# VectorE evicts the turned normalised rows, and block 1's self-attention goes by turns

## The chip, the cores and the metric

One Trainium2 chip, 8 cores. Each core takes 4 of the 32 sequences through both blocks; nothing passes between cores, and the weights are the same for all. The metric is the device time of the slowest core in microseconds, the median of the runs. Everything is float32 (float32r where operands are split into a high and a low part).

## The reference

Two transformer blocks one after the other, on x (32 sequences x 100 rows x 256), a condition c (256) and a context (361 rows x 192):

```
# block 0, 16 heads of 16
mod = silu(c) @ W_ada + b_ada                 # six vectors: shift and scale, three times
x += attend(heads(h1 @ W_qkv)) @ W_proj       # h1 = ln(x) * (1 + scale) + shift
x += attend(h2 @ W_q, ctx @ W_k, ctx @ W_v) @ W_out      # ctx = context @ W_ctx + b_ctx
x += gelu(h3 @ W_fc1) @ W_fc2
# block 1, 16 heads of 64, rotary positions on queries and keys
x += attn(adaln(x), adaln(x)) ; x += attn(adaln(x), ln(context)) ; x += gelu(adaln(x) @ w1) @ w2
```

## The kernel before

**Stages.** Each block has, per sequence, a self-attention (100 keys), a cross-attention (361 keys) and an MLP. Attention is cut into 160 groups: 4 per sequence for a self-attention (4 heads in one group), 16 per sequence for a cross-attention (one head in one group). `Schedule.ORDER` (L265) lists the attentions in the order in which they run: block 0 self 0 to 3 (groups 0 to 15), block 0 cross 0, 1, 2 (16 to 63), block 1 self 0, 1 (64 to 71), block 0 cross 3 (72 to 87), block 1 cross 0 (88 to 103), block 1 self 2, 3 (104 to 111), block 1 cross 1, 2, 3 (112 to 159).

**A group.** TensorE makes the scores (`scores`, L1500, two groups at a time), VectorE the negative maximum (`maximum`, L1104), ScalarE the exponentials with their sum (L1059), TensorE turns the probabilities (`transposes`, L1541 and L1546), VectorE or ScalarE copies them from PSUM for two groups (`copy_turned`: L1112 on VectorE, L1069 on ScalarE; ACT_COPIES, L257, names the pairs that ScalarE copies), TensorE multiplies by the values (`values`, L1595). The scores of group n wait until the pair n-4 has been copied, as four PSUM banks hold scores.

**Dense steps.** Everything else is a step with a name kind/block/sequence/part, placed by hand in TIMETABLE (L132): a line `62:` lists the steps of slot 62. `a` stands for sequences 0 and 1 together, `b` for 2 and 3, `c` for 2 alone, `d` for 3 alone. The kinds that matter here: `st`, `nm` = statistics and normalised rows; `t` = the normalised rows turned by TensorE (L1398) and evicted from PSUM with scale and shift (L966, four instructions of 128x100 for two sequences, two for one); `q`, `k`, `v`, `q2`, `ck`, `cv`, `f1`, `f2` = projections, all matmuls of L1323; `r1`, `r2` = the inverted sums spread out on GpSimd (L837), turned and copied by `n1`, `n2`, which scale the features; `o1`, `o2` = output projections, added to x by L1257; `cs`, `ws`, `qs`, `ks`, `ct`, `cnm`, `cst` = splitting and normalising of context, weights, queries and keys; `hot` = one matmul on constants. In block 1 `q`, `k`, `q2`, `ck` get their rotary positions: ScalarE evicts (L892), VectorE multiplies and shuffles (L1182, L1184), GpSimd multiplies and adds (L820, L821).

**The order on each engine.** ENGINES (L100) says which engines take part in a step: L = TensorE, A = ScalarE, D = VectorE, P = GpSimd. Each engine walks the slots two at a time: first its work on the groups, then the steps of both slots. On TensorE that is scores of n and n+1, transposes of n-2 and n-1, the dense steps of slots n and n+1, values of n-4 and n-3. On VectorE and GpSimd a step that ScalarE also takes part in comes one slot later (L290), unless it carries a `!`. Each engine is strictly in order. There are three PSUM banks for dense steps, taken in turn (`free_bank`). Behind slot 159 there is no attention left but the last values, and slots only order the steps.

**The place of the change.** `("q", 1)` and `("k", 1)` come in four parts of two chunks each ("banks" 0 to 3). Heads are cut in two parts: groups 0 and 1 of a sequence read banks 0 and 1, groups 2 and 3 read banks 2 and 3. The scores of a block 1 self-attention wait for GpSimd (L1524):

```
banks = {h // 2 // PER_BANK for h in group_heads(L, kind, g)}
pe.wait_ge(pool_done, max(POOLS[rotated, 1, pair, bank] for rotated in "qk" for bank in banks))
```

Before, sequence 0's four groups come first, then sequence 1's, so the third group already needs banks 2 and 3 of both.

Of the kernel before, what the change touches and what calls it, by code (L numbers as in the profile page):

```python
# [1693 lines left out]
```

## Time and profile before

| what | us |
|---|---|
| median of 3 runs | 431.25 |
| the three runs | 430.26, 431.25, 477.68 |
| the profiled execution, device time | 432.07 |
| its span on the slowest core (core 6) | 430.3 |
| spans of the 8 cores | 426.1 to 430.3 |

The profile is of one execution, on the slowest of its cores. Its device time is 1.8 us longer than its span; its device time is 0.8 us above the median. Busy time of an engine is the time in which an instruction ran on it; PE is TensorE's matmuls, PEld its weight loads, DVE VectorE, ACT ScalarE, POOL GpSimd. The number in brackets at the end of a line of the timeline is the idle time ahead of that instruction and what ended it.

### The profile page before, as it was taken

The numbers are of one execution on the slowest core, as the hardware profiler recorded it, in microseconds if no ns is written. First come the engines' busy times: TensorE is split into PE (matmuls) and PEld (weight loads), VectorE is DVE, ScalarE is ACT, GpSimd is POOL, SyncE is SP. The second block draws the span as 40 slices with busy tenths as digits, with TensorE's granted clock in tenths as the row PEclk, the third lists the DMA queues.
The fourth block names the chain that finished last, engine by engine and source line by source line (L and its number), as shares of the span: only waits on it lengthen the run. The fifth ranks groups of instructions, "written<-read, shape, count | busy, mean of one in ns | idle before, by whom it ended". The sixth has DMA issues, their size and how long they took to land.

```text
span 430.3 us, 11100 instructions; the slowest of 8 cores (426.1 to 430.3 us)
## 1 busy us (share of the span) xinstructions
PE 395.9 (92%) x4041; PEld 325.6 (76%) x4041; DVE 302.4 (70%) x716; ACT 287.1 (67%) x908; POOL 204.8 (48%) x238
## 2 busy tenths in 40 slices
PE   0988898898899989999999999999999999999997
PEld 0676686667777848778888877888888788888786
DVE  3457758766725656789893797688899988688621
ACT  1299886886785447678874755984855679666542
POOL 3203163445415792148853299465359746364110
PEclk9999999998999996999999999999999999999999
DMA  7992029821100300010000510000010000000000
GB/s 179 271 310 81 2 51 274 296 61 50 48 4 1 133 0 3 2 35 4 0 2 2 204 37 2 2 2 2 2 36 3 2 0 2 2 2 2 2 21 19
DMA packets 12298, 23.15 MB, mean 54 GB/s; under 512 B 4480, under 2 KB 8944, under 8 KB 10836
## 3 DMA queue, kind: packets, MB, share of 16 engines
q1 hardware_dynamic: 11680, 22.02, 17.3%
q8 instruction: 33, 0.54, 0.5%
q10 hardware_dynamic: 564, 0.41, 0.4%
q14 instruction: 21, 0.17, 0.1%
HBM read 22.02 MB, written 0.41 MB: 52 GB/s over the span
## 4 chain that ended last, share of the span: by engine, by line
PE 62%; DVE 15%; ACT 10%; issue 5%; POOL 4%; DMA 2%; SPq 1%; DVEq 0%; POOLq 0%; ACTq 0%
PE dense L1323 37%; PE attention L1529 11%; DVE arena L1104 5%; PE features_out L1595 5%; ACT arena L1059 5%; PE attention L1546 4%; DVE arena L1112 3%; DVE arena L1182 2%; POOL arena L820 2%; DMA arena<-in_w_k 2%; POOL arena L821 2%; PE dense L1460 1%; DVE arena L1225 1%; PE dense L1398 1%; ACT arena L966 1%
## 5 line engine op out<-in xcount | busy, mean ns | idle before, releaser
L1323 PE MATMUL dense<-arena 128*128 128x200 f32 (+4 forms) x752 | 161.1, 365 | 4.2 <-ACT arena L892 0.8
L1323 PEld LDWEIGHTS dense<-arena 128*128 128x128 f32 (+1 forms) x752 | 121.2, 181 | 27.8 <-issue 7.0
L1059 ACT ACTIVATE arena<-attention,arena 128x361 f32<-128x361 f32 (+1 forms) x256 | 113.0, 462 | 36.5 <-DVE arena L1104 35.7
L1104 DVE TENSOR_REDUCE arena<-attention 128x1 f32<-128x361 f32 (+1 forms) x160 | 78.8, 533 | 32.1 <-PE attention L1529 31.0
L820 POOL TENSOR_TENSOR arena<-arena 128x361 f32<-128x361 f32 (+1 forms) x56 | 59.7, 1066 | 55.6 <-DVE arena L1184 53.1
L821 POOL TENSOR_TENSOR arena<-arena 128x361 f32<-128x361 f32 (+1 forms) x56 | 61.5, 1098 | 4.4
L1529 PE MATMUL attention<-kc,q_split 64*128 64x362 f32 x384 | 49.5, 363 | 6.3 <-DVE arena L1112 4.1
L1059 ACT ACTIVATION_READ_ACCUMULATOR arena<-attention,arena 128x1 f32 (+1 forms) x256 | 54.4, 212 | 0.0
L1182 DVE TENSOR_TENSOR arena<-arena 128x361 f32<-128x361 f32 (+1 forms) x56 | 42.9, 767 | 13.5 <-ACT arena L892 11.7
L808 POOL TENSOR_TENSOR arena<-arena 100x1 f32<-100x1 f32 (+1 forms) x28 | 17.3, 618 | 66.2 <-DVE arena L1136 58.7
L1529 PEld LDWEIGHTS attention<-kc,q_split 64*128 64x128 f32 x384 | 30.0, 187 | 19.5 <-DVE arena L1112 9.3
L1595 PE MATMUL features_out<-arena 128*64 128x100 f32 (+5 forms) x1024 | 44.2, 259 | 0.2 <-issue 0.2
L1595 PEld LDWEIGHTS features_out<-arena 128*64 128x64 f32 (+5 forms) x1024 | 34.2, 126 | 10.3 <-issue 7.5
L1546 PEld LDWEIGHTS attention<-arena 64*128 64x128 f32 (+1 forms) x768 | 37.6, 157 | 4.5 <-ACT arena L1059 3.1
L892 ACT ACTIVATE arena<-dense 128x361 f32<-128x361 f32 (+1 forms) x56 | 27.0, 490 | 20.5 <-PE dense L1323 15.8
L1112 DVE COPY arena<-attention 128x600 f32<-128x600 f32 (+2 forms) x60 | 39.0, 668 | 1.3 <-PE attention L1546 1.2
L1546 PE MATMUL attention<-arena 64*128 64x64 f32 (+1 forms) x768 | 38.8, 234 | 1.0 <-ACT arena L1059 0.7
L1323 PE MATMUL dense<-ctx_split,ck_split 128*128 128x362 f32 x160 | 35.1, 351 | 1.2 <-DVE ctx_split L1241 1.2
L837 POOL COPY arena<-arena 100x512 f32<-100x512 f32 (+3 forms) x24 | 13.2, 549 | 47.6 <-DVE arena L1126 28.6
L1257 DVE TENSOR_TENSOR arena<-dense,arena 100x256 f32<-100x256 f32 x40 | 16.7, 419 | 26.5 <-PE dense L1323 24.6
L1069 ACT COPY arena<-attention 128x600 f32<-128x600 f32 (+2 forms) x36 | 22.6, 638 | 16.6 <-PE attention L1546 16.3
L1323 PE MATMUL dense<-cv_split,ctx_split 128*128 128x512 f32 (+1 forms) x120 | 32.9, 409 | 0.0
(93 smaller groups left out, 524.7 us busy)
## 6 DMA issues: line engine op xcount, KB each, us to landing
arena<-in_w_f SPq DMA_DIRECT2D x4, 1024.0 KB, 11.1
arena<-in_wmod SPq DMA_DIRECT2D x1, 1024.0 KB, 8.1
arena<-in_wada SPq DMA_DIRECT2D x1, 1024.0 KB, 11.6
arena<-in_w_q SPq DMA_DIRECT2D x1, 1024.0 KB, 7.7
arena<-in_w_k SPq DMA_DIRECT2D x1, 1024.0 KB, 10.8
arena<-in_w_v SPq DMA_DIRECT2D x1, 1024.0 KB, 13.9
arena<-in_w_o SPq DMA_DIRECT2D x1, 1024.0 KB, 16.1
arena<-in_w_co SPq DMA_DIRECT2D x1, 1024.0 KB, 12.7
```

Of the source, the lines that this page charges most:

```text
L820: then_wait(nc.gpsimd.tensor_tensor(runs, runs, repeat(cos[:, 0:n], shape), ALU.mult))
L821: nc.gpsimd.tensor_tensor(dst, dst, swapped[:, ri % ROPE_SLOTS, 0:reps * n], ALU.add).then_inc(pool_done, 1)
L892: return nc.scalar.activation(dst, dense_bank(step)[:, 0:reps * n], ACT.Copy, scale=SCALE[1] if kind in ("q", "q2") else 1.0)
L1059: ins = nc.scalar.activation(prob[0:rows_, n % PROBS, k * keys:(k + 1) * keys], score_of(n)[0:rows_, k * keys:(k + 1) * keys], ACT.Exp, bi ...
L1069: ins = nc.scalar.copy(dst, src)
L1104: nc.vector.tensor_reduce(negmax[0:rows_, n % ATTENTION_BANKS, 0:heads], score_of(n)[0:rows_, 0:heads * keys].rearrange("p (h k) -> p h k" ...
L1112: ins = nc.vector.tensor_copy(dst, src)
L1182: then_wait(nc.vector.tensor_tensor(sw.rearrange("p (r n) -> p r n", n=n), dst.rearrange("p (r n) -> p r n", n=n), repeat(sin[:, 0:n], [P, ...
L1323: mm = nc.tensor.matmul(out_, stationary, moving, start=(n == 0), stop=(n == len(pairs) - 1))
L1529: mm = nc.tensor.matmul(acc, query, key, start=start, stop=stop)
L1546: mm = nc.tensor.transpose(turned_rows(n, t, half)[0:mn], prob[rows_, n % PROBS, m0:m0 + mn], ident[rows_, rows_])
L1595: mm = nc.tensor.matmul(acc, vals, probs, start=start, stop=stop)
```

## The change

Three edits, and the whole timetable with them.

1. The eviction of the turned normalised rows (`t`, twelve steps, 48 instructions are issued for them before) moves from ScalarE to VectorE; `t` becomes "LD" in ENGINES, so that it comes in its own slot. The steps that read it wait for VectorE.
2. Block 1's self-attentions of a pair go by turns: part 0 (groups 0 and 1) of the first sequence, part 0 of the second, then part 1 of the first, part 1 of the second.
3. ACT_COPIES: ScalarE copies 27 pairs, not 33, and none of a self-attention (before three: pairs 0, 106, 110).

Other slots for many steps; the order of TensorE, ScalarE, VectorE and GpSimd follows from them.

```diff
-           "st": "DP", "nm": "D", "bias": "P", "t": "LA", "v": "LA", "cv": "LA",
+           "st": "DP", "nm": "D", "bias": "P", "t": "LD", "v": "LA", "cv": "LA",
...
-   -1: st/0/3/0 st/0/0/0 st/0/1/0 bias/0/0/0 st/0/2/0 silu r1/0/0/0 nm/0/1/0 mod0a bias/0/1/0 foldb nm/0/0/0 mod0at
-      t/0/a/0 nm/0/3/0 foldv! nm/0/2/0 foldbt bias/0/2/0 q/0/a/0 k/0/a/0 t/0/b/0
-    1: foldk! k/0/b/0
+   -1: st/0/3/0 st/0/0/0 silu mod0a st/0/1/0 nm/0/0/0 bias/0/1/0 mod0at foldb nm/0/1/0 st/0/2/0 t/0/a/0 bias/0/2/0
+      foldv! foldbt nm/0/3/0 r1/0/0/0 nm/0/2/0 q/0/a/0 k/0/a/0 t/0/b/0
+    0: k/0/b/0
+    1: foldk
...
-   12: nm/0/0/1 o1/0/1/0 st/0/1/1 v/0/3/0 v/0/2/0 bias/0/1/1 r1/0/2/0 nm/0/1/1 t/0/a/1 bias/0/3/0 cv/0/0/1 cs/0/1/0!
-      ck/0/0/1 q2/0/a/0! qs/0/0/0
+   12: o1/0/1/0 v/0/2/0 cv/0/0/1 st/0/1/1 nm/0/0/1 v/0/3/0 nm/0/1/1 t/0/a/1 cs/0/1/0! ck/0/0/1! q2/0/a/0!
...
-   52: ws/1/0/4 r2/0/1/0 o2/0/1/0 st/0/1/2 nm/0/0/2 cv/0/2/1
-   53: ck/0/2/1 ws/1/0/5 nm/0/1/2 bias/0/0/2
-   54: t/0/a/2 hot/0/0/0
+   47: nm/0/0/2
+   52: r2/0/1/0 qs/0/2/1 o2/0/1/0 st/0/1/2 ws/1/0/4 bias/0/0/2 cv/0/2/1
+   53: nm/0/1/2 ck/0/2/1
+   54: bias/0/1/2 t/0/a/2 ws/1/0/5!
...
-   60: q/1/a/0! k/1/a/0 cv/0/3/1 q/1/a/1!
-   62: k/1/a/1! q/1/a/2 k/1/a/2! v/1/0/0 k/1/a/3 v/1/0/1
-   63: q/1/a/3! bias/1/0/0 r2/0/2/0 v/1/1/0 v/1/1/1 r1/1/0/0
-   66: hot/0/1/0 cst/1/0/0 n2/0/2/0 b2/0/2/0
+   60: k/1/a/0! q/1/a/0 k/1/a/1
+   62: q/1/a/1! cv/0/3/1 q/1/a/2 k/1/a/2! v/1/0/0
+   63: r2/0/2/0 k/1/a/3 q/1/a/3
+   64: hot/0/1/0 cst/1/0/0 v/1/1/0 v/1/1/1
+   66: r1/1/0/0 r1/1/1/0 n2/0/2/0! v/1/0/1 b2/0/2/0 qs/0/3/1
...
-  136: bias/1/0/2 ks/1/2/5 ck/1/2/6 bias/1/1/2 ct/1/3/0 ck/1/2/7 f1/1/a/0 f1/1/a/1
-  138: f2/1/0/0 ck/1/3/0 qs/1/2/3! ks/1/2/7 qs/1/3/0 n2/1/2/0 f1/1/a/2 f1/1/a/3
+  137: f1/1/a/0 f1/1/a/1 ct/1/3/1 ks/1/2/6
+  139: f1/1/a/2 ck/1/3/1 n2/1/2/0
+  140: ks/1/3/0! qs/1/3/0 cv/1/3/0 ck/1/3/2! f1/1/a/3
...
-    0 24 32 34 38 46 50 60 72 74 76 78 80 82 84 86 88 96 98 100 102 106 110 112 116 122 124 128 132 140 142 154
-    156
+    18 24 34 38 42 46 52 62 72 74 76 80 82 86 92 96 98 102 112 124 126 130 132 136 140 142 144
...
         for L, kind, s in self.ORDER:
-            self.first[L, kind, s] = len(self.groups)
+            by_turns = (L, kind) == (1, "self")
+            if by_turns and s % PAIR:
+                continue
+            seqs = range(s, s + PAIR) if by_turns else (s,)
             for p in range(PARTS[L]):
-                self.part_at[L, kind, s, p] = len(self.parts)
-                self.parts.append((L, kind, s, p))
-            self.groups += [(L, kind, s, g) for g in range(H // HEADS_OF[kind])]
+                for b in seqs:
+                    if p == 0:
+                        self.first[L, kind, b] = len(self.groups)
+                    self.part_at[L, kind, b, p] = len(self.parts)
+                    self.parts.append((L, kind, b, p))
+                    per_part = PART_HEADS[L] // HEADS_OF[kind]
+                    self.groups += [(L, kind, b, g) for g in range(p * per_part, (p + 1) * per_part)]
...
-                                ins = nc.scalar.activation(hT[:, b // PAIR, c, b % PAIR * N:(b % PAIR + 1) * N], ps[:, o:o + N],
-                                                           ACT.Identity, bias=mods[L][:, m + c, b:b + 1],
-                                                           scale=mods[L][:, m + C + c, b:b + 1])
+                                ins = nc.vector.tensor_scalar(hT[:, b // PAIR, c, b % PAIR * N:(b % PAIR + 1) * N], ps[:, o:o + N],
+                                                              mods[L][:, m + C + c, b:b + 1], mods[L][:, m + c, b:b + 1],
+                                                              ALU.mult, ALU.add)
...
-                        pe.wait_ge(act_done, ACTS["t", L, s, STAGED[kind]])
+                        pe.wait_ge(dve_done, DVES["t", L, s, STAGED[kind]])
```

## Rows read from the trace of the kernel before

**Rows 1.** The page's busy times by engine, share of the span, instructions.

```profile
PE 395.9 (92%) x4041; PEld 325.6 (76%) x4041; DVE 302.4 (70%) x716; ACT 287.1 (67%) x908; POOL 204.8 (48%) x238
```

**Rows 2.** Windows of core 6: length, busy time (and instructions) by engine, clock, DMA.

```profile
100.00:104.00 4.00, 2.58 (x49) 2.19 (x48) 2.41 (x6) 2.63 (x8) 2.75 (x4) 0.92 0.47 135
104.00:108.00 4.00, 4.00 (x60) 3.04 (x58) 2.31 (x5) 2.20 (x9) 0.00 (x0) 0.65 0.00 0
...
160.00:164.00 4.00, 2.49 (x33) 2.38 (x33) 1.62 (x4) 2.48 (x15) 2.32 (x4) 0.67 0.02 4
164.00:168.00 4.00, 4.00 (x44) 3.09 (x46) 2.90 (x12) 3.36 (x19) 1.48 (x2) 0.50 0.00 0
```

**Rows 3.** Timeline of PE: start, length, line, out<-in, count, idle ahead.

```profile
10.74 1.08 PE L1330 MATMUL dense<-arena,narrow 128*32 128x128 f32 x16 [10.74 <-DMA arena<-in_wada]
...
143.48 13.90 PE L1323 MATMUL dense<-arena 128*128 128x200 f32 x56
...
157.96 0.95 PE L1529 MATMUL attention<-arena 64*100 64x100 f32 x16
158.75 0.59 PE L1546 MATMUL attention<-arena 64*128 64x64 f32 x12
161.51 1.66 PE L1529 MATMUL attention<-arena 64*100 64x100 f32 x16 [2.17 <-POOL arena L821]
```

**Rows 4.** Timeline of POOL around the ropes of block 1's queries and keys.

```profile
144.47 1.20 POOL L820 TENSOR_TENSOR arena<-arena 128x400 f32<-128x400 f32 x1 [1.22 <-DVE arena L1184]
...
160.34 1.02 POOL L821 TENSOR_TENSOR arena<-arena 128x400 f32<-128x400 f32 x1
```

**Rows 5.** Groups of instructions, shapes apart: busy, mean ns, idle before.

```profile
L966 ACT ACTIVATE arena<-dense,arena 128x100 f32<-128x100 f32 x48 | 17.1, 442 | 5.6 <-PE dense L1398 5.6
...
L1069 ACT COPY arena<-attention 128x600 f32<-128x600 f32 x30 | 19.9, 663 | 16.6 <-PE attention L1546 16.3
...
L1045 ACT ACT_TABLE_LOAD x6 | 7.7, 1283 | 0.1
...
L1112 DVE COPY arena<-attention 128x600 f32<-128x600 f32 x34 | 26.0, 763 | 1.3 <-PE attention L1546 1.2
...
L1225 DVE TENSOR_SCALAR arena<-arena 100x256 f32<-100x256 f32 x24 | 12.4, 529 | 4.8 <-POOL arena L808 4.2 <-PE dense L1398 0.4
...
L1149 DVE SCALAR_TENSOR_TENSOR arena<-dense,arena 128x8 f32<-128x8 f32 x6 | 0.6, 156 | 1.7 <-PE dense L1376 1.7
```

**Rows 6.** Two lines of VectorE, each shape's shortest, median and longest ns.

```profile
L1257 DVE TENSOR_TENSOR arena<-dense,arena x40: 403/423/426, 42.8 to 427.6; 100x256 f32<-100x256 f32 x40
...
L1225 DVE TENSOR_SCALAR arena<-arena x24: 403/412/1382, 12.5 to 417.3; 100x256 f32<-100x256 f32 x24
```

**Rows 7.** Timeline of all engines in the first stage.

```profile
22.44 1.41 ACT L966 ACTIVATE arena<-dense,arena 128x100 f32<-128x100 f32 x4
...
22.75 0.95 PE L1529 MATMUL attention<-arena 64*100 64x100 f32 x16 [0.64 <-DVE arena L1289]
...
28.82 0.95 ACT L1069 COPY arena<-attention 100x512 f32<-100x512 f32 x2
...
32.65 0.65 PE L1541 MATMUL attention<-arena 64*100 64x64 f32 x16 [0.78 <-ACT arena L1059]
```

**Rows 8.** Timeline of PE: two waits for normalised rows, and context values.

```profile
53.10 0.54 PE L1398 MATMUL dense<-arena 100*128 100x100 f32 x4 [1.38 <-DVE arena L1225]
...
53.42 0.81 PE L1323 MATMUL dense<-folded_v,ctx_split 128*105 128x256 f32 x5
...
113.12 0.53 PE L1398 MATMUL dense<-arena 100*128 100x100 f32 x4 [1.19 <-DVE arena L1225]
```

**Rows 9.** Windows late in block 1: busy time by engine.

```profile
312.00:340.00 28.00, 27.27 (x261) 23.42 (x259) 26.30 (x61) 16.56 (x44) 20.62 (x21) 1.00 0.06 16
340.00:368.00 28.00, 26.16 (x235) 22.57 (x232) 25.06 (x49) 24.48 (x58) 15.15 (x17) 1.00 0.00 1
```

**Rows 10.** A window of core 3, with its granted clock.

```profile
156.00:172.00 16.00, 13.61 (x213) 11.03 (x212) 11.30 (x32) 11.18 (x62) 7.75 (x10) 0.89 0.01 2
```

More of the change, by code:

```diff
@@ new lines @@
+   10: st/0/0/1 b1/0/1/0
+   11: cv/0/0/0
+   12: o1/0/1/0 v/0/2/0 cv/0/0/1 st/0/1/1 nm/0/0/1 v/0/3/0 nm/0/1/1 t/0/a/1 cs/0/1/0! ck/0/0/1! q2/0/a/0!
+   13: n1/0/2/0 qs/0/0/0 r1/0/3/0
+   15: ck/0/1/0 cv/0/1/0 qs/0/0/1
+   16: ck/0/1/1
+   17: b1/0/2/0
+   19: n1/0/3/0
+   20: o1/0/2/0
+   21: b1/0/3/0
+   22: qs/0/1/0
+   23: st/0/2/1
+   24: o1/0/3/0 cs/0/2/0 st/0/3/1 cv/0/1/1
+   25: bias/0/0/1
+   26: ws/1/0/0! nm/0/3/1
+   27: nm/0/2/1 bias/0/1/1 r2/0/0/0
+   28: t/0/b/1
+   31: ws/1/0/1!
@@ new lines @@
+   33: q2/0/b/0
+   34: n2/0/0/0
+   35: bias/0/2/1 qs/0/1/1
+   36: bias/0/3/1
+   37: ck/0/2/0
+   38: b2/0/0/0
+   40: o2/0/0/0
+   42: qs/0/2/0 ws/1/0/2 st/0/0/2 ws/1/0/3
+   45: cv/0/2/0
+   47: nm/0/0/2
+   50: n2/0/1/0! b2/0/1/0
+   52: r2/0/1/0 qs/0/2/1 o2/0/1/0 st/0/1/2 ws/1/0/4 bias/0/0/2 cv/0/2/1
+   53: nm/0/1/2 ck/0/2/1
+   54: bias/0/1/2 t/0/a/2 ws/1/0/5!
+   56: f1/0/a/0
+   57: f1/0/a/1
+   58: hot/0/0/0 f1/0/a/2 f1/0/a/3 f2/0/0/0 cs/0/3/0! f2/0/0/1 st/1/0/0 ws/1/0/6! f2/0/1/0 nm/1/0/0 f2/0/1/1
+      st/1/1/0 ck/0/3/0! nm/1/1/0 ws/1/0/7
@@ new lines @@
+   91: qs/1/0/2 b2/0/3/0
+   92: cv/1/0/4 ks/1/0/4 o2/0/3/0 st/0/3/2
+   93: ck/1/0/5! q2/1/a/3 nm/0/3/2
+   94: r2/1/0/0 ck/1/0/6 t/0/b/2
+   95: ks/1/0/5
+   96: f1/0/b/0 bias/0/3/2 f1/0/b/1 f1/0/b/2 qs/1/0/3 bias/0/2/2 f1/0/b/3 f2/0/2/0 ks/1/0/6! f2/0/2/1 st/1/2/0
+      f2/0/3/0 cnm/1/1/0 f2/0/3/1 st/1/3/0 nm/1/2/0 cv/1/0/5 ck/1/0/7 hot/0/4/0 nm/1/3/0 t/1/b/0
+   97: ct/1/1/0
+   98: k/1/b/0 bias/1/2/0 bias/1/0/1 q/1/b/0 ks/1/0/7 v/1/3/0 k/1/b/1
+   99: ct/1/1/1! q/1/b/1!
+  100: q/1/b/2 n2/1/0/0! v/1/2/0
@@ new lines @@
+  101: q/1/b/3! qs/1/1/0
+  102: k/1/b/2! ck/1/1/0! r2/1/0/1
+  103: k/1/b/3 qs/1/1/1
+  104: r1/1/2/0 cv/1/1/0 v/1/3/1
+  106: o2/1/0/0 cst/1/2/0 ck/1/1/1
+  107: r1/1/3/0 n2/1/0/1 ks/1/1/0!
+  108: ck/1/1/2!
+  109: v/1/2/1 n1/1/2/0 ks/1/1/1 bias/1/3/0
+  110: r1/1/2/1 ck/1/1/3! cv/1/1/1
+  111: n1/1/3/0 r1/1/3/1 ks/1/1/2
+  112: n1/1/2/1 cv/1/1/2 ks/1/1/3 o1/1/2/0 ck/1/1/4! qs/1/1/2
+  113: ck/1/1/5
+  114: ks/1/1/4!
+  115: o1/1/2/1 n1/1/3/1! ck/1/1/6!
+  116: o1/1/3/0 ks/1/1/5! cv/1/1/3
+  118: st/1/2/1 o1/1/3/1 bias/1/1/1 st/1/3/1 nm/1/2/1 cv/1/1/4 cnm/1/2/0 nm/1/3/1 ck/1/1/7 qs/1/1/3
@@ new lines @@
+  119: cv/1/1/5 ct/1/2/0 t/1/b/1
+  121: ks/1/1/6! q2/1/b/0! ks/1/1/7 o2/1/0/1 ct/1/2/1 r2/1/1/0
+  124: qs/1/2/0 ck/1/2/0 n2/1/1/0 q2/1/b/1 ck/1/2/1 ks/1/2/0 st/1/0/2
+  125: q2/1/b/2! o2/1/1/0 nm/1/0/2 cv/1/2/0 cst/1/3/0 ck/1/2/2
+  127: r2/1/1/1 qs/1/2/1! ks/1/2/1 cv/1/2/1
+  128: ck/1/2/3!
+  129: ks/1/2/2 q2/1/b/3
+  130: cv/1/2/2 ck/1/2/4 n2/1/1/1! ks/1/2/3 bias/1/2/1
+  132: o2/1/1/1 ck/1/2/5 cv/1/2/3 qs/1/2/2 st/1/1/2
+  133: bias/1/0/2 ks/1/2/4! nm/1/1/2
+  135: cv/1/2/4 bias/1/3/1 cnm/1/3/0 r2/1/2/0 ck/1/2/6 t/1/a/2
@@ L255 @@
+  152: cv/1/3/5
+  155: ks/1/3/7 nm/1/2/2
+  156: r2/1/3/0 n2/1/3/0!
+  157: f2/1/0/1
+  158: r2/1/3/1
+  159: t/1/c/2
+  162: o2/1/3/0
+  163: n2/1/3/1!
+  165: f1/1/c/0 o2/1/3/1 st/1/3/2 nm/1/3/2 bias/1/2/2
+  170: f1/1/c/1 f2/1/2/0
+  176: t/1/d/2 f2/1/2/1
+  178: f1/1/d/0 f1/1/d/1
+  179: bias/1/3/2
+  184: f2/1/3/0 f2/1/3/1
 """
 ACT_COPIES = """
-    0 24 32 34 38 46 50 60 72 74 76 78 80 82 84 86 88 96 98 100 102 106 110 112 116 122 124 128 132 140 142 154
-    156
+    18 24 34 38 42 46 52 62 72 74 76 80 82 86 92 96 98 102 112 124 126 130 132 136 140 142 144
```

149 lines of the change are left out of this document (37 added, 112 removed).

## The prediction

> **What bounds the kernel now.** I read four views in this order. First the page's busy times: PE is busy 395.9 of 430.3 us, VectorE 302.4, ScalarE 287.1 [rows 1]. So the matmuls bound the whole, and an edit that takes no matmul away (this one takes none) can win only the 430.3 - 395.9 = 34.4 us in which PE stands still, and the time in which it runs slowly. Second, the windows, for the clock. From 160 to 168 us the granted clock is 0.67 and then 0.50, and around 104 us 0.65 [rows 2]: PE is at the lower of its two levels, 1.2 GHz, for part of it, and does half the work. Third, PE's timeline, for its gaps. One stands out: 2.17 us ahead of the scores at 161.51, which GpSimd's rotary addition ended [rows 3], and it is right behind this gap that the clock falls. Fourth, GpSimd's timeline says why: eight rotations of queries and keys stand back to back until 161.36, each some 2.4 us [rows 4].
>
> Of the 34.4 us PE waits 10.7 for its first weights [rows 3]; the change leaves the order of the loads alone, so they stay. 23.7 are left, the store behind the last matmul among them (it stays too, as the tail's matmuls keep their order). The gap above is the largest of these, the rest are gaps of up to 1.4 us.
>
> **Turns: the gap at 161.51.** Groups 64, 65 need the rotations of banks 0 and 1. Before, groups 66, 67 are sequence 0's second part and need banks 2 and 3, the last rotation included. By turns they are sequence 1's first part, and need banks 0 and 1 again; banks 2 and 3 are needed only by groups 68, 69. Step by step with the durations that the same timeline shows for each kind:
> - Slots 62 and 63 issue 56 matmuls in 13.90 us [rows 3], 0.248 each: five projections of eight, four value blocks of four (0.99 us). Three value blocks go behind the scores of 64. These scores move from 157.96 to about 155.0.
> - Slot 64 is then scores 0.8, turned probabilities 0.6, hot 0.6 and two value blocks 2.0: 4.0 us, so the scores of 66 stand at 159.0. Slot 66 (scores 0.8, transposes 0.6, the inverse sums 0.2, a value block 1.0, values 0.7) takes 3.3 us: scores of 68 at 162.3.
> - What is late next is GpSimd. In the new order k/1/a/3 and q/1/a/3 come behind r2/0/2/0, which waits for the reciprocal behind VectorE's maxima of 64 and 65: scores at 155.0 + 0.95 + maxima 1.05 + reciprocal 0.2 = 157.2. Then the spreading 0.4 and two rotations of (161.36 - 144.47) / 7 = 2.41 us [rows 4]: 162.5. The scores of 68 wait 0.2 us.
> So 2.17 us go and 0.2 come: -2.0. The same turns at groups 104 to 111 meet no gap over 0.2 us and are worth 0.
>
> **Turns: the clock.** From 160 to 168 us the clock costs (1 - 0.67) x 4 + 0.5 x 4 = 3.3 us of matmul [rows 2]. If PE has no gap there it should stay at 2.4 GHz: -3.3. The second dip (104 to 108: 0.35 x 4 = 1.4 us) has another place: pairs of block 0's cross-attention with no dense work in their slots. Their order and their number of ScalarE copies (six from pair 16 to pair 50, before and after) stay, so I leave that dip in.
>
> **The eviction by VectorE.** ScalarE loses 48 instructions of 0.442 us, 17.1 us busy [rows 5]. The price on VectorE isn't in the trace. Its lower end is the row from PSUM with 8 elements, 0.156 us; its upper end the 256 elements from PSUM, 0.423 in the median [rows 5, 6]. Between them lie 248 elements, so 1.08 ns each, and 100 elements come to 0.156 + 92 x 0.00108 = 0.255 us: 48 x 0.255 = 12.2 us more for VectorE (7.5 to 20). Four of them take 1.0 us against ScalarE's 1.41 [rows 7], 0.4 us less latency, but they now queue behind a copy of 0.76 or a pair of maxima; I take 0 for the latency (from -0.4 to +0.5 for each of the twelve, -5 to +6 if all stood on the path; PE waited for L966 only three times).
>
> One rule of the Trainium skill bears on whether these instructions stretch. The row first: from PSUM, L1257 never takes over 0.426 us, while from SBUF L1225 has a median of 0.412 and a longest of 1.382 [rows 6]. "SBUF — State Buffer", section "SBUF: two separate sides", says that VectorE and GpSimd lock each other out of one shared pair of ports, for the whole instruction, when VectorE runs in a two-port mode or reads two SBUF operands. By it an eviction whose tile comes from PSUM stays at its 0.25 us; did it stretch as L1225's mean does (529/412), the sum would be 48 x 0.33 = 15.7 us. The trace agrees with the rule.
>
> **The copies.** ScalarE copies six pairs fewer, three of them of a self-attention in two instructions each: some 9 x 0.64 = 5.8 us change sides. With the eviction VectorE goes from 302.4 to about 320 us, ScalarE from 287.1 to 264 + the loads below. In the first stage this is worth something: ScalarE is at its work without a break from 22.4 to 36 us, and with the eviction of 1.41 and the copy of 0.95 [rows 7] gone from it, the waits of PE at 22.75 (0.64) and 32.65 (0.78) can close. VectorE takes 1.0 us ahead of the first maxima for it. I take -0.9 of these 1.42 us (0 to -1.4).
>
> **Other slots.** At 53.10 PE waits 1.38 us for normalised rows [rows 8]; now cv/0/0/1, five matmuls of 0.81 us, come ahead of that step: -0.8. At 113.12 it waits 1.19; nm/0/0/2, 0.41 us of VectorE, no longer stands ahead of nm/0/1/2: -0.4. Late in block 1 the MLP's first projection is spread over slots 137, 139, 140, so exponentials stand between its parts once more: ScalarE loads tables seven times each way, not six: 2 x 1.283 = 2.6 us [rows 5], near 365 us, where it is busy 24.5 of 28 and VectorE 25.1 [rows 9]. The t step at slot 135 leaves ScalarE there (-1.4) and puts 1.0 on VectorE. Other work left these slots for 144 to 148. I take +1.0 (0 to +3). All other moved steps go past neighbours by a slot or two; no DMA gets an earlier or later condition that PE waits for: 0 (-3 to +3).
>
> **The sum**, against the profiled execution's own 432.1: -2.0 - 3.3 - 0.9 - 0.8 - 0.4 + 1.0 = -6.4, so 425.7. The median of the runs lies 0.8 below the profiled execution: 424.9, I say 425.
>
> **The rivals.**
> 1. The gap closes, the clock still falls. For it: the dip at 104 us follows gaps no longer than 0.8 us each [rows 2], so no gap of 2 us is needed; and on core 3 the same stretch shows 0.89 where a full dip gives 0.79, so dips vary between cores [rows 10], and the slowest core counts. Against: PE's slots 64 to 68 are now full. Price: 3.3 us back, 428.
> 2. The waits go deeper. Of the 23.7 us of gaps I have closed 4.1 (2.0 + 0.9 + 0.8 + 0.4), only where I could name the edit; a timetable in which every engine's steps moved can close a fifth more of them, 4.6 us, and with them the dip at 104 us, 1.4: 425 - 6 = 419. For it: ScalarE becomes freer in every stage. Against: in block 0's cross-attention the pace is scores, maxima, VectorE's copy, scores, some 2.5 us for a pair, which nothing here shortens.
> 3. VectorE becomes the bound, slower than before. Place: 312 to 368 us, where it is busy 51.4 of 56 [rows 9], and the pairs paced by its copies. Mechanism: each t step stands between maxima and copy, so the scores four groups on come later. Price: twelve times (1.0 + 0.7 of queue - 1.4) = 3.6, nine copies more at 0.6 on that path 5.4, the tables' 2.6 in full, against -5.3 for gap and clock and nothing for the rest: 432.1 + 6.3 = 438. It decides from the point where VectorE's 4.6 idle us in that window are used up; known additions there are 2 x 1.0, so it needs the evictions to cost over twice my price. The Trainium skill, "Perfetto Trace Analysis", section "Optimizing Scalar/DVE Operations", speaks for this rival: where VectorE is saturated, work is to go from it to ScalarE, and this edit goes the other way. The trace has VectorE at 70% over the whole, and over 90% only there.
> 4. The turns don't do what they say: the rotations of banks 2 and 3 behind r2/0/2/0 come so late that the same wait stands at the scores of 68, with the clock's fall. That needs the 162.5 above to be 2 us later. Then only -1.1 of the rest is left: 431.
>
> **How the numbers follow.** Forecast 0.42, rival 1 0.25, rival 2 0.20, rival 3 0.07, rival 4 0.06. 2% of 431.25 is 8.6 us, about what a measurement of this kernel can tell from no change: faster means under 422.6, slower over 439.9. Rival 2 lies on the faster side nearly whole (0.18), and the forecast's own spread of 3 us puts some 0.2 of its chance there (0.09): 0.27. Slower takes half of rival 3 and an unnamed rest: 0.05. Within: 0.68. The range for 8 in 10 goes from rival 2's 419 to rival 4's 431.
>
> **What would show it.** Right: the scores of groups 66 start within 0.3 us of the end of the matmuls ahead of them; a granted clock of 1.00 from 150 to 175 us; VectorE's new line with 48 instructions of 0.25 us, its busy time near 320; 7 + 7 table loads; PE's first gaps behind 22 us under 0.5 us. Wrong: a clock of 0.5 right behind 155 us (rival 1), a wait of over 1 us on GpSimd at the scores of 68 (rival 4), PE's gaps ended by VectorE from 312 to 368 us summing to over 3 us (rival 3), PE's idle time under 22 us in all (rival 2). The forecast is wrong if the median is outside 419 to 431.

## The result and the profile after

The changed kernel took 434.48 us (median of 6 runs, 433.84 to 435.78) beside 431.14 for the kernel before: 1.0071 times its time, 95% interval 1.0049 to 1.0092. The forecast was 425.0 us, with a range to 431. So it is slower by 3 us, not faster by 6: a small difference, under 1%, but its interval lies wholly above 1, and the time lies above the forecast's range. In the comparisons, runs disturbed by a lower clock on a whole die are left out; one experiment (the thirteenth) kept two runs and has no interval, and the profile of the fifteenth was disturbed and isn't used.

The page of after, which answers to [rows 1]:

```profile
span 433.2 us, 11103 instructions; the slowest of 8 cores (428.9 to 433.2 us)
...
PE 396.9 (92%) x4041; PEld 324.8 (75%) x4041; DVE 322.3 (74%) x773; ACT 269.8 (62%) x853; POOL 205.2 (47%) x238
```

The busy times came out nearly as forecast: VectorE 322 (forecast 320), ScalarE 270 (forecast 264 and 2.6 for the loads). These are figures of one core. In the mean of the eight cores, from before to after, PE's busy time grows from 393.4 to 396.0 us and its idle time only from 34.5 to 35.2. The matmuls are the same; half of the added busy time is the clock, as what it takes, (1 - granted clock) x span, goes from 3.0 to 4.3 us in the mean of the cores. Did the turns do their part? The timeline of PE in after, core 3, around groups 64 to 68, answers to [rows 3]:

```profile
155.57 0.95 PE L1546 MATMUL attention<-arena 64*100 64x100 f32 x16
...
157.42 3.59 PE L1340 MATMUL dense<-arena 128*100 128x512 f32 x8
160.94 0.95 PE L1546 MATMUL attention<-arena 64*100 64x100 f32 x16
...
165.01 0.95 PE L1546 MATMUL attention<-arena 64*100 64x100 f32 x16
```

No bracket stands behind the three scores: none of them waits. They stand 5.4 and 4.1 us apart, where the forecast had 4.0 and 3.3. The last rotation of GpSimd, which ended at 161.36 before [rows 4], still comes late, and nothing waits for it now:

```profile
162.48 1.03 POOL L838 TENSOR_TENSOR arena<-arena 128x400 f32<-128x400 f32 x1
```

Windows of core 3 in after (length, busy time and instructions by engine, granted clock, DMA), to be held beside [rows 2, 10]:

```profile
36.00:40.00 4.00, 3.07 (x30) 1.96 (x26) 3.53 (x11) 4.00 (x23) 2.57 (x3) 0.77 0.00 0
40.00:44.00 4.00, 4.00 (x57) 3.31 (x57) 2.97 (x10) 2.64 (x14) 0.70 (x2) 0.80 0.12 26
...
80.00:84.00 4.00, 2.93 (x46) 2.27 (x46) 4.00 (x10) 2.12 (x7) 1.70 (x2) 0.82 1.03 285
84.00:88.00 4.00, 3.77 (x23) 3.58 (x24) 1.94 (x5) 1.98 (x7) 1.13 (x2) 0.50 0.58 207
...
156.00:164.00 8.00, 8.00 (x72) 4.46 (x68) 6.69 (x21) 5.81 (x28) 6.93 (x8) 1.00 0.02 4
164.00:172.00 8.00, 6.48 (x117) 5.12 (x116) 6.38 (x13) 5.70 (x29) 4.49 (x6) 1.00 0.01 2
```

Core 3 of before in two of these windows:

```profile
36.00:40.00 4.00, 3.85 (x74) 2.89 (x69) 3.65 (x15) 3.38 (x19) 1.59 (x1) 1.00 0.00 0
84.00:88.00 4.00, 3.87 (x65) 3.02 (x65) 2.43 (x6) 3.18 (x9) 3.77 (x4) 1.00 0.20 78
```

The clock is full from 156 to 172 us, as forecast. But it is at its lower level for part of 36 to 44 and for most of 80 to 88 us, where core 3 of before had 1.00. In after four cores of eight show a clock under 1.00 from 36 to 44 us and six from 76 to 92 us; in before none does. Groups of instructions in after, as in [rows 5] (busy, mean ns, idle before), and below them the shortest, median and longest of the two lines that answer to [rows 6]:

```profile
L1118 DVE COPY arena<-attention 128x600 f32<-128x600 f32 x37 | 28.4, 767 | 0.2 <-PE attention L1563 0.2
...
L1242 DVE TENSOR_SCALAR arena<-arena 100x256 f32<-100x256 f32 x24 | 15.4, 648 | 2.9 <-POOL arena L825 2.6
L1231 DVE TENSOR_SCALAR arena<-dense,arena 128x100 f32<-128x100 f32 x48 | 15.0, 372 | 3.6 <-PE dense L1415 3.6
...
L1051 ACT ACT_TABLE_LOAD x7 | 9.0, 1283 | 0.1
```

```profile
L1231 DVE TENSOR_SCALAR arena<-dense,arena x48: 365/373/382, 15.6 to 422.1; 128x100 f32<-128x100 f32 x48
...
L1242 DVE TENSOR_SCALAR arena<-arena x24: 397/414/1728, 11.1 to 420.1; 100x256 f32<-100x256 f32 x24
```

L1231 is the eviction on VectorE: 372 ns each, against the estimate of 255. L1242 are the normalisations (L1225 before), whose mean rose from 529 to 648 ns.

**Where the time went.** To place a loss I read the start of each pair's scores from PE's timeline on all eight cores. At some groups the same dense work lies behind in every version, so their starts can be compared. The table gives the mean over the cores, in us, for before, and for each other profile the difference from it. The start of the stream alone varies by 0.6 us between profiles, and a dip of the clock on some of the cores weighs by their share. How much one profile can differ from another of the same order is seen on after, e7, e11 and e14, which are the same up to slot 119: they lie from +2.6 to +4.1 at group 34 and from -3.6 to -1.7 at group 80. So differences under 2 us between two rows, where dips are in play, show nothing by themselves; what a row gains or loses between two of its columns is surer where no clock dips.

| | 12 | 34 | 60 | 80 | 96 | 124 | 138 | span |
|---|---|---|---|---|---|---|---|---|
| before | 46.0 | 83.3 | 133.9 | 190.2 | 221.2 | 313.2 | 354.0 | 427.9 |
| after | +1.5 | +4.1 | +2.9 | -1.7 | +0.2 | +0.1 | +2.0 | +3.3 |
| e1 turns alone | 0.0 | 0.0 | +0.3 | -4.4 | -4.4 | -4.4 | -4.4 | -4.4 |
| e2 eviction alone | -0.8 | -0.8 | +0.5 | -1.0 | -0.1 | +1.5 | +2.0 | +2.1 |
| e3 both | -0.9 | -0.9 | 0.0 | -5.3 | -4.5 | -2.8 | -2.3 | -2.2 |
| e4 after, eviction on ScalarE | +0.6 | +2.6 | +2.5 | -2.7 | -1.3 | -0.6 | +1.4 | +2.6 |
| e5 after, old start slots | -1.3 | +3.6 | +3.0 | -1.6 | +0.3 | +0.4 | +2.2 | +2.5 |
| e9 the same, mended | -0.8 | +1.0 | +0.8 | -3.5 | -1.5 | -1.6 | +0.3 | +0.6 |
| e6 after, old slots 20 to 36 | +1.3 | +1.4 | +0.3 | -4.8 | -2.8 | -2.9 | -1.0 | -0.8 |
| e10 after, one step moved | +1.6 | +1.2 | +0.4 | -3.9 | -1.9 | -2.0 | -0.3 | +1.0 |
| e7 after, old slots from 120 | +1.3 | +2.6 | +1.5 | -3.6 | -1.7 | -1.6 | -1.5 | -1.4 |
| e11 after, six table loads | +1.0 | +3.2 | +2.3 | -2.2 | -0.2 | -0.2 | +1.6 | +2.5 |
| e14 after, old slots from 138 | +1.0 | +3.1 | +2.4 | -2.1 | -0.1 | -0.1 | +1.7 | +1.7 |
| e13 after, three places mended | -0.9 | -1.5 | -2.0 | -6.9 | -4.9 | -4.8 | -4.7 | -4.5 |
| e8 turns and slots 40 to 59 | -0.2 | -0.2 | -0.5 | -5.2 | -5.2 | -5.2 | -5.2 | -5.1 |
| e12 e8, first two evictions | -1.0 | -1.0 | -1.1 | -5.8 | -5.8 | -5.7 | -5.7 | -5.8 |

The row of after shows four stretches: a loss up to group 34, a gain of 4.6 from 60 to 80 (the turns), a loss from 80 to 96, and a loss behind 124. No experiment restores the slots from 80 to 96 alone: of the 1.9 us there e2 shows 0.9 with the eviction on VectorE, and e4 loses 1.4 with it on ScalarE, so that part stays open. My first theory was that the eviction on VectorE made the losses.

### The profile page after: what moved, and what is told of

The parts are those of the page before. It is cut to its first block, busy times and chain, and to the rows that moved or that the text cites. A ratio compares the mean times of both kernels' runs of the same rounds, so it can differ in the third digit from the quotient of the medians.

```text
span 433.2 us, 11103 instructions; the slowest of 8 cores (428.9 to 433.2 us)
## 1 busy us (share of the span) xinstructions
PE 396.9 (92%) x4041; PEld 324.8 (75%) x4041; DVE 322.3 (74%) x773; ACT 269.8 (62%) x853; POOL 205.2 (47%) x238
## 4 chain that ended last, share of the span: by engine, by line
PE 51%; DVE 26%; ACT 10%; issue 8%; POOL 2%; DMA 2%; SPq 1%; ACTq 0%; DVEq 0%; POOLq 0%
PE dense L1340 31%; PE attention L1546 8%; DVE arena L1110 6%; PE features_out L1612 4%; ACT arena L1065 4%; DVE arena L1188 4%; DVE arena L1118 3%; PE attention L1563 2%; DVE kc L1287 2%; DVE arena L1231 2%; DMA arena<-in_wada 2%; PE dense L1477 1%; DVE arena L1190 1%; DVE arena L1242 1%; ACT L1051 1%
## 5 line engine op out<-in xcount | busy, mean ns | idle before, releaser
L1340 PE MATMUL dense<-arena 128*128 128x200 f32 (+4 forms) x752 | 164.5, 368 | 6.0 <-DVE arena L1231 1.6
L837 POOL TENSOR_TENSOR arena<-arena 128x361 f32<-128x361 f32 (+1 forms) x56 | 59.8, 1069 | 61.9 <-DVE arena L1190 59.9
L838 POOL TENSOR_TENSOR arena<-arena 128x361 f32<-128x361 f32 (+1 forms) x56 | 59.9, 1070 | 4.4
L1188 DVE TENSOR_TENSOR arena<-arena 128x361 f32<-128x361 f32 (+1 forms) x56 | 39.6, 707 | 13.5 <-ACT arena L909 10.8
L1118 DVE COPY arena<-attention 128x600 f32<-128x600 f32 (+1 forms) x69 | 44.5, 664 | 0.2 <-PE attention L1563 0.2
L825 POOL TENSOR_TENSOR arena<-arena 100x1 f32<-100x1 f32 (+1 forms) x28 | 18.9, 674 | 54.3 <-DVE arena L1142 51.4
L1340 PE MATMUL dense<-cv_split,ctx_split 128*128 128x512 f32 (+1 forms) x120 | 34.2, 415 | 0.0
L1340 PE MATMUL dense<-ctx_split,ck_split 128*128 128x362 f32 x160 | 33.7, 343 | 0.3 <-DVE ctx_split L1258 0.2
L1190 DVE STREAM_SHUFFLE arena<-arena 128x361 f32<-128x361 f32 (+1 forms) x56 | 32.6, 582 | 0.0
```

The source lines that it names most:

```text
L837: then_wait(nc.gpsimd.tensor_tensor(runs, runs, repeat(cos[:, 0:n], shape), ALU.mult))
L838: nc.gpsimd.tensor_tensor(dst, dst, swapped[:, ri % ROPE_SLOTS, 0:reps * n], ALU.add).then_inc(pool_done, 1)
L1118: ins = nc.vector.tensor_copy(dst, src)
L1188: then_wait(nc.vector.tensor_tensor(sw.rearrange("p (r n) -> p r n", n=n), dst.rearrange("p (r n) -> p r n", n=n), repeat(sin[:, 0:n], [P, ...
L1190: return nc.vector.stream_shuffle(sw, sw, SWAP)
L1340: mm = nc.tensor.matmul(out_, stationary, moving, start=(n == 0), stop=(n == len(pairs) - 1))
```

## The experiments

Times are ratios to the kernel before, measured in the same call, with 95% intervals; 0.01 is 4.3 us.

**One change alone: e1 to e4.** e1 is before with the edit of `Schedule.__init__`, the slots 60 to 77 of the change (with bias/1/0/0 in slot 59), and in slots 106 to 113:

```diff
-  106: cst/1/2/0 r1/1/2/1 ...        108: r1/1/3/0 ...
+  106: cst/1/2/0 r1/1/3/0 ...        108: r1/1/2/1 ...
-  110: n1/1/2/1 ...                  113: ck/1/1/4 n1/1/3/0! ...
+  110: n1/1/3/0 ...                  113: ck/1/1/4 n1/1/2/1 ...
```

> The kernel before with the turns alone: the groups by turns, slots 60 to 77 as the change has them, two steps swapped at slots 106 to 113; the eviction stays on ScalarE, all other slots and the copies stay as before. Theory (the turns gain what was predicted and the rest of the change gives it back): the wait of 2.2 us at group 66 and the slow clock from 160 to 168 us go, -3.5 to -5 us against before, 426 to 428 us. Rival (a clock dip closed in one place opens in another, whatever the edit): within 1 us of before, 430 to 432, with a new stretch at the lower clock.

Measured 0.9903 (0.9869 to 0.9938), -4.2 us. Core 3 of e1, PE at groups 64, 66 and 68:

```profile
150.43 0.95 PE L1533 MATMUL attention<-arena 64*100 64x100 f32 x16
...
152.28 3.59 PE L1327 MATMUL dense<-arena 128*100 128x512 f32 x8
155.80 0.95 PE L1533 MATMUL attention<-arena 64*100 64x100 f32 x16
...
159.87 0.95 PE L1533 MATMUL attention<-arena 64*100 64x100 f32 x16
```

The wait and the dip behind it are gone: from 152 to 176 us all eight cores show 1.00. No dip opened in a new place (the one at 104 us shows on three cores, on one before). In the mean of the cores PE's idle time falls by 2.0 us (34.5 to 32.5) and the time taken by the clock by 2.3 (3.0 to 0.7). The turns are worth what the forecast gave them within the interval, and the rival falls.

e2 is before with the eviction moved, as in the diff of the change (`"t": "LD"`, the code, PE's two waits), and no slot touched; e3 is e1 and e2 together.

> The kernel before with the eviction of the turned normalised rows on VectorE and nothing else changed. Theory: the four instructions (1.23 us) stand between VectorE's copy and the next maxima in several of the twelve places; +1.5 to +4 us against before, 433 to 435. Rival (the engine of the eviction is neutral, the slots are the cause): within 1 us of before.

> Both together, the turns and the eviction on VectorE, on the timetable and the copies of before. Theory: the two add up, -4 and +2.5, so 429 to 431 us; the changed kernel's 434.5 lies above it by what the other slots and the copies cost, some 4 us. Rival (the slots of the change were what made room for the eviction on VectorE): 435 or more, over the changed kernel.

e2 measured 1.0086 (1.0050 to 1.0122), +3.7 us; e3 0.9997 (0.9964 to 1.0030). The product of e1 and e2 is 0.9988: the two add up. In the mean of the cores e2 adds 2.0 us of idle time to PE (34.5 to 36.5) and hardly any at the lower clock (3.0 to 3.1), so its cost is waits. The table tells where e2 pays. It gains 0.8 us at the start, loses 1.3 from 34 to 60 and has it back by 80 (six of its cores show the dip at 104 us, and fewer the one at 160), and loses 2.5 from 80 to 124 and 0.5 more by 138. One such place on core 4, VectorE and then PE:

```profile
237.11 1.25 DVE L1214 TENSOR_SCALAR arena<-dense,arena 128x100 f32<-128x100 f32 x4
...
240.16 1.82 DVE L1235 TENSOR_SCALAR arena<-arena 128x256 f32<-128x256 f32 x3
```

```profile
238.50 2.95 PE L1323 MATMUL dense<-arena 128*128 128x200 f32 x16 [0.54 <-DVE arena L1214]
242.13 0.50 PE L1437 MATMUL dense<-arena 128*128 128x128 f32 x3 [0.69 <-DVE arena L1235]
```

Core 0 of before, with the eviction on ScalarE:

```profile
239.88 2.95 PE L1323 MATMUL dense<-arena 128*128 128x200 f32 x16 [0.46 <-ACT arena L966]
242.66 0.47 PE L1437 MATMUL dense<-arena 128*128 128x128 f32 x3
```

```profile
240.46 1.82 DVE L1235 TENSOR_SCALAR arena<-arena 128x256 f32<-128x256 f32 x3
```

The wait for the eviction itself hardly grew (0.46 to 0.54). The new one, 0.69 us, is for the context's normalisation. It starts 1.66 us behind PE's projections in e2 and 0.58 behind them in before, as it now queues behind the eviction on VectorE.

> The changed kernel with the eviction back on ScalarE; turns, slots and copies stay as changed. Theory: -1.5 to -3 us against the changed kernel, 431.5 to 433, the pair at slot 30 starts 0.5 us or more earlier and the slow clock from 82 to 90 us is gone. Rival (slots and copies hold the loss, and with these copies ScalarE is needed free): 434 to 436.

e4 measured 1.0100 (1.0061 to 1.0139): not faster than the changed kernel, and not told apart from its 1.0071. The rival's number came, and my theory that the eviction opens the gap ahead of group 30 fell. Core 3 of e4, with the eviction on ScalarE, then core 7 of after:

```profile
79.79 0.54 PE L1415 MATMUL dense<-arena 100*128 100x100 f32 x4 [0.62 <-DVE arena L1242]
81.27 1.27 PE L1546 MATMUL attention<-kc,q_split 64*128 64x362 f32 x6 [0.94 <-DVE arena L1129]
```

```profile
79.82 0.53 PE L1415 MATMUL dense<-arena 100*128 100x100 f32 x4 [0.61 <-DVE arena L1242]
81.30 0.77 PE L1546 MATMUL attention<-kc,q_split 64*128 64x362 f32 x6 [0.95 <-DVE arena L1118]
```

Both waits are the same. With the turns, the change's slots and copies cost 2.0% with ScalarE evicting (1.0100/0.9903) and 0.7% with VectorE (1.0071/0.9997). So what each part costs depends on the other. On the slots of before the engine costs 3.7 us; on the slots and copies of the change it costs nothing that these runs show. The slots and copies cost 8.5 us beside the eviction on ScalarE and 3.1 beside the one on VectorE, and they are the part that loses in both.

**The start slots: e5 and e9.** In after, slot 4 puts the context split ahead of mod0b on ScalarE. Core 7, ScalarE and then PE:

```profile
37.09 0.83 ACT L932 CAST ctx_split<-arena 128x722 fp32r<-128x722 f32 x1
37.77 0.69 ACT L961 COPY arena<-dense 128x256 f32<-128x256 f32 x2
```

```profile
36.06 0.95 PE L1546 MATMUL attention<-arena 64*100 64x100 f32 x16 [0.55 <-DVE arena L1118]
37.28 0.65 PE L1558 MATMUL attention<-arena 64*100 64x64 f32 x16 [0.27 <-ACT arena L1065]
38.61 0.41 PE L1393 MATMUL dense<-arena 128*128 128x128 f32 x2 [0.67 <-ACT arena L961]
```

Three waits in 3 us, 1.5 together; core 3 has the same three. e5 and e9 are after with slots -1 to 11 of before, and the one copy of slot 0 on ScalarE; e9 adds:

```diff
+   11: bias/0/3/0 r1/0/2/0
-   12: ... bias/0/3/0 r1/0/2/0
```

> The changed kernel with the slots -1 to 11 and the one copy of slot 0 as before (two steps that the change had drawn ahead stand in slot 12 again). Theory (the slots of the first stage cost 2.5 us, as group 12 starts 2.5 us later in the changed kernel than with turns and eviction on the old slots, mean of the cores): -2 to -3 us against the changed kernel, 431.5 to 432.5, and no slow clock at 38 to 42 us. Rival (the later stages wait for something else, or a dip comes back elsewhere): 434 or more.

> The start slots of before once more, on the changed kernel, with the inverse sums r1/0/2/0 (and bias/0/3/0) in slot 11, ahead of the context split. In the fifth experiment they stood behind it and PE waited 1.8 us for them at 55.5 us. Theory: the gain of 2.4 to 2.8 us up to group 12 is kept to group 26, and the kernel takes 431.5 to 433. Rival (the gain is lost again by group 34 in whatever way): 434 to 436.

e5 measured 1.0126 (1.0087 to 1.0166). It gained 2.8 us on after up to group 12 and lost them at once, by my own edit. I had put r1/0/2/0, the inverse sums, behind the context split on GpSimd, and PE waited for them (core 3):

```profile
55.48 0.36 PE L1471 MATMUL dense<-arena 100*128 100x100 f32 x2 [1.76 <-POOL arena L848]
```

e9 measured 1.0020 (1.0000 to 1.0039), 2.2 us under the changed kernel, and in the profile 2.4 earlier at group 12 and 3.1 at group 34. The two intervals don't meet, so the start slots' loss is real. Which of their moved steps makes it was not separated. The split ahead of mod0b explains the waits at 36 to 38 us; but 0.8 us of the loss stands at group 0 already (22.2 us in the mean of the six profiles with the change's slots there, 21.4 in the five that have before's and the eviction on VectorE), so slot -1 has a part.

**One moved step: e6 and e10.** Core 7 of after, VectorE and GpSimd ahead of group 30:

```profile
77.25 2.43 DVE L1242 TENSOR_SCALAR arena<-arena 100x256 f32<-100x256 f32 x2
...
81.17 1.23 DVE L1231 TENSOR_SCALAR arena<-dense,arena 128x100 f32<-128x100 f32 x4
```

```profile
77.22 1.59 POOL L864 TENSOR_TENSOR ctx_split<-arena,ctx_split 128x722 fp32r<-128x722 f32 x1
```

Core 3 of before, the same two normalisations:

```profile
76.25 0.74 DVE L1225 TENSOR_SCALAR arena<-arena 100x256 f32<-100x256 f32 x2
```

Two normalisations whose median is 0.41 us each take 2.43 together, on every core 2.43 or 2.44, from the same moment at which GpSimd's subtraction of cs/0/2/0 runs; its 1.59 and two times 0.41 make 2.41. e6 takes slots 20 to 36 of before; e10 moves that one step:

```diff
-   24: o1/0/3/0 cs/0/2/0 st/0/3/1 cv/0/1/1
+   24: o1/0/3/0 st/0/3/1 cv/0/1/1
-   31: ws/1/0/1!
+   31: cs/0/2/0! ws/1/0/1!
```

> The changed kernel with the slots 20 to 36 and their copies as before: the context split cs/0/2/0 of ScalarE and GpSimd goes from slot 24 back to slot 31, off VectorE's normalisations of slots 26 and 27. Theory: those normalisations take 0.75 us again and not 2.4, group 30 starts 1 us earlier, the slow clock at 82 to 90 us goes: -2 to -3.5 us against the changed kernel, 431 to 432.5. Rival (the four evictions at slot 28 alone open the gap): the dip stays, 434 to 435.

> The changed kernel with one step moved: cs/0/2/0 from slot 24 to slot 31, where it stood before. Theory (VectorE's two normalisations ahead of t/0/b/1 take 2.4 us because GpSimd's subtraction runs beside them): they take 0.75 to 0.85 us, group 30 starts 0.6 to 1.2 us earlier, the slow clock at 82 to 90 us goes, -1.5 to -2.5 us on the changed kernel: 432 to 433. Rival (the four evictions of slot 28 hold group 30 back by themselves): group 30 less than 0.3 us earlier, the dip stays, 434 to 435.

e6 measured 1.0029 (1.0004 to 1.0053), e10 1.0023 (1.0004 to 1.0043): the single step is the whole of what these slots cost, 2 us. Core 7 of e10, VectorE and then PE:

```profile
74.90 1.08 DVE L1239 TENSOR_SCALAR arena<-arena 100x256 f32<-100x256 f32 x2
```

```profile
76.80 0.56 PE L1412 MATMUL dense<-arena 100*128 100x100 f32 x4
77.75 0.77 PE L1543 MATMUL attention<-kc,q_split 64*128 64x362 f32 x6 [0.38 <-DVE arena L1115]
```

The two normalisations take 1.08 us, not 2.43 (and not the 0.75 to 0.85 expected: a shorter GpSimd instruction, 0.64 us, stands beside them). The waits of 0.61 and 0.95 shrank to 0 and 0.38, and all eight cores show a clock of 1.00 from 76 to 92 us, as all eight of e6 do. At group 34 e10 lies 2.1 us under the mean of the four profiles that have the change's slots there (3.3 and 1.2).

**The late slots: e7, e11 and e14.** e7 and e14 are after with the slots and copies of before from 120 and from 138 on; e11 is one line:

```diff
-  139: f1/1/a/2 ck/1/3/1 n2/1/2/0
+  139: f1/1/a/2 f1/1/a/3 ck/1/3/1 n2/1/2/0
```

and f1/1/a/3 leaves slot 140.

> The changed kernel with the slots from 120 on and their copies as before. Theory (groups 124 to 148 take 75.0 us in the changed kernel and 71.3 with turns and eviction on the old slots, mean of the cores): -2 to -3.5 us against the changed kernel, 431 to 432.5. Rival (what the late slots lose was a delay handed on from before them, and the old slots meet it too): 434 or more.

> The changed kernel with f1/1/a/3 drawn from slot 140 to slot 139, directly behind f1/1/a/2, so that ScalarE loads its tables six times each way as before. Theory (late slots lose by the two further table loads, 2.6 us of ScalarE on the path): groups 138 to 148 take 1.5 to 2.5 us less, 432 to 433. Rival (the order of the other late steps holds the loss): less than 0.7 us, 434.

> The changed kernel with the slots from 138 on, and their copies, as before; those from 120 to 137 stay as changed. Theory (the loss sits behind the MLP's first projection, in groups 138 to 148, 32.4 us against 30.0): 2 to 2.4 us less there, 0.5 to 1 us of it lost again in groups 148 to 158, where the changed order takes 17.1 us and the old 18.0: 432.5 to 433.5. Rival (groups 124 to 138, 42.7 against 40.9, are the larger part): 434.

e7 measured 1.0020 (0.9997 to 1.0043), -2.2 us on the changed kernel. e11 measured 1.0058 (1.0036 to 1.0080): 0.6 us less, not told apart from nothing. So the tables aren't the main part; my expectation missed, and its rival's number came. e14 measured 1.0076 (1.0038 to 1.0113), which can't be told from the changed kernel: a miss too, and again the rival's number. The table is finer: from 124 to 138 after loses 1.9 us on before and e7 0.1; from 138 to the end after loses 1.3, e11 0.9 and e14 nothing. One wait of the second half is seen on core 7 of after, for the gelu whose table had to be loaded:

```profile
372.89 1.97 PE L1340 MATMUL dense<-arena 128*100 128x256 f32 x8 [0.89 <-ACT arena L1051]
```

Which steps of slots 120 to 137 hold the other 1.9 us I didn't separate.

**Do the places add up: e13.** After with e9's and e10's edits and e7's slots.

> The changed kernel with all three repairs at once: the start slots of the ninth experiment, the step cs/0/2/0 at slot 31, the slots from 120 on as before. Theory (three separate places, each worth 0.5% of the time): the gains add up, 1.0071 - 3 x 0.005 = 0.992 of before, 427 to 428.5 us. Rival (each repair closes the same loss, or one's gain is another's new wait): 0.998 of before or more, 430 to 432.

It has two runs, 427.5 and 429.0 us, beside 431.0 for before. For the sum I take the mean span of the cores over all the runs compared: 430.6 us for after, 428.0 for e9, 428.4 for e10, 428.0 for e7 and 423.9 for e13. (Single profiles would give e7 4.7 us, but 1.9 of them stand ahead of slot 120, where e7 and after are the same.) The three alone gain 2.6, 2.2 and 2.6, 7.4 us together, and all at once 6.7. They are largely separate losses. About half of it is clock: it takes 4.3 us of after's profile and 0.5 of e13's, in the mean of the cores, and PE's idle time falls from 35.2 to 32.0. With these mended, the rest of the change's slots is 2.3 us better than before's (e13 against e3), most of it between groups 96 and 124.

**A better kernel: e8, e12, e15.** e8 is e1 with slots 40 to 59 of the change. e12 adds one line, with both engines' code kept and PE's waits choosing by it:

```diff
 def engines_of(step):
+    if step[0] == "t" and step in (("t", 0, (0, 1), 0), ("t", 0, (2, 3), 0)):
+        return "LD"
```

e15 adds slots 12 to 19 of the change.

> The turns alone, as in the first experiment, and with them the slots 40 to 59 of the change, which close the gap of 1.2 us ahead of group 56; eviction on ScalarE, the rest and the copies as before. Theory: the gain of that stage (1.4 us on a core with no dip, and the dip at 104 us on three of the eight cores with it) comes on top of the turns: 425 to 426.5 us, under the 427.1 of the turns alone. Rival (the gap is closed only with VectorE's copies there as the change has them): 427 to 428.

> The best so far (turns, slots 40 to 59 of the change) with only the two evictions of the start, t/0/a/0 and t/0/b/0, on VectorE; the other ten stay on ScalarE. Theory (the eviction on VectorE pays at the start, 0.8 us up to group 6, where VectorE idles, and costs behind slots 79, 95, 119 and 134, 2.8 us): 0.5 to 0.9 us under the eighth experiment, 425.3 to 425.9. Rival (the start is bound by what comes from memory): 426 to 427.

> Turns, slots 40 to 59 and the two first evictions on VectorE as in the twelfth experiment, and the slots 12 to 19 of the change too (r1/0/2/0 and bias/0/3/0 in slot 11), which closed 0.8 us between groups 12 and 26 on the changed kernel. Theory: 0.6 to 0.9 us under the twelfth, 0.988 to 0.989 of before, 426 to 426.8 us. Rival (ScalarE's eviction of t/0/a/1 in slot 12 takes the gain, as VectorE had it there): 0.990 to 0.991.

They measured 0.9898 (0.9856 to 0.9940), 0.9903 (0.9886 to 0.9921) and 0.9893 (0.9861 to 0.9925). All three beat both kernels, the one before by some 4 us; between them and e1 the runs can't tell. So e8's expectation was met, and those of e12 and e15, a further gain each, were not shown. In the profiles e8 is 0.7 us under e1 and e12 0.7 under e8, the latter at group 12, where it was expected and where e2 and e3 have it too (0.8 and 0.9); the slowest core, which sets the time, does not show it.

## Why the prediction was wrong, by its steps

- **Turns, gap and clock: -2.0 and -3.3.** Held. e1 gives -4.2 us (-5.7 to -2.7) for the two, and the clock is 1.00 there. Rival 4 didn't come. That nothing waits at group 68 was in part luck: the forecast read 0.248 us for each of 56 matmuls of two shapes, and so 0.99 for a value block of four. The two value blocks of slot 64 take 3.59 us, not 2.0. The last rotation ended 7.9 us behind the scores of 64, near the 7.5 forecast, but the scores of 68 came 9.4 behind them, not 7.3.
- **"I take 0 for the latency".** This step failed on the slots of before. Alone, the eviction on VectorE costs +3.7 us (2.2 to 5.3), although it gains 0.8 at the start. In the changed kernel it is not shown to cost anything: e4, which takes it back, is no faster. I asked who waits for the eviction, and at the place shown that wait hardly grew (0.46 to 0.54 us); I left out what is queued behind it on VectorE: normalisations, copies and maxima for which PE does wait. Part of it is the price: 372 ns, not 255, so four take 1.25 us and not 1.0, hardly under ScalarE's 1.41 [rows 7]. The line through two rows of other instructions [rows 5, 6] was a poor estimate. That it never stretches (365 to 382) did hold. "SBUF — State Buffer", section "SBUF: two separate sides", of the Trainium skill has VectorE contend with GpSimd only in a two-port mode or with two SBUF inputs, and this instruction reads its tile from PSUM.
- **"All other moved steps go past neighbours by a slot or two: 0".** This is the larger failure, as mending slots brings 6.7 us in the mean of the cores: cs/0/2/0 went past seven slots, onto VectorE's normalisations. By the same section of the Trainium skill, VectorE and GpSimd lock each other out for a whole instruction when VectorE works from SBUF in a two-port mode, and the trace agrees (2.43 us for two of 0.41 beside one of 1.59). I had used the rule for the added instruction and not for the moved one. e10: some 2 us. Part of these is the clock, which fell behind the waits that this made, on six cores of eight.
- **The start: -0.9.** The eviction does give 0.8 (e2), and the slots of the start take 2.2 (e9). I had counted ScalarE's freed time, not the order of its queue: the split of 0.83 us ahead of mod0b. Of the waits that were to go [rows 7] the 0.78 went, the 0.64 became 0.96 (core 3 of after, the first scores), and 0.55, 0.27 and 0.67 opened at 36 to 38 us:

```profile
22.94 0.95 PE L1546 MATMUL attention<-arena 64*100 64x100 f32 x16 [0.96 <-DVE arena L1306]
```

- **Gap at 53: -0.8, gap at 113: -0.4.** The second held: on core 7 of after that wait is 0.50 us, for 1.19. After gains 1.2 us from group 34 to 60, and e8 is 0.6 better there than e1, though fewer dips at 104 us are in both. The first brought next to nothing. In place of the 1.38 us [rows 8] PE waits for the eviction of v/0/3/0 (a value projection of the self-attention) and for the rows' own, on core 7:

```profile
54.48 0.54 PE L1415 MATMUL dense<-arena 100*128 100x100 f32 x4 [0.75 <-ACT arena L1000]
...
56.45 1.59 PE L1340 MATMUL dense<-arena 128*128 128x200 f32 x8 [0.57 <-DVE arena L1231]
```

- **Late slots: +1.0 (0 to +3).** The sign held, the size was 2.2 us in time and 3.2 in the profile, and the term was laid on the wrong cause: e11 gives the tables 0.6 of it, and which steps hold the rest stays open.
- **Rivals.** Rival 1 spoke of the clock falling at the same place; it fell at two others. Rival 3 had the right sign and the right mechanism, what queues behind an eviction on VectorE, but it asked for a saturated VectorE (92%, [rows 9]), and its sign, over 3 us of gaps of PE ended by VectorE from 312 to 368 us, didn't come (1.2 us on core 3). The Trainium skill, "Perfetto Trace Analysis", section "Optimizing Scalar/DVE Operations", speaks of a saturated VectorE. I set that aside, as VectorE was at 70%; e2 shows a cost at that share.

By addition in this order: turns -4.2, eviction +3.7, slots and copies +3.2 (1.0071/0.9997), together +2.7, measured +3.1. In the other order: turns -4.2, slots and copies +8.5 (1.0100/0.9903), eviction -1.2 (1.0071/1.0100), which is within the noise. The forecast had -5.3, 0 and -1.1 for the three.

## What to carry to other kernels

Where many steps move at once, check each against what it now stands beside: here the slots lose more than the engine does. When work changes engines, price the queue that it joins: list what stands behind it there and who waits for that, at every one of its places; a total of busy time, 70% or 90%, doesn't tell. A long GpSimd instruction that a timetable moves is to be checked against VectorE's instructions on SBUF beside it, as closely as a moved matmul against its operands. And where a change holds several edits, one of them may be worth more alone than the whole: here the turns, 1% faster by themselves, inside a change that is 0.7% slower.
